# Reordering the set-up stage of a macaron block (FFN, state-space mixer, FFN): row-block accumulation in eight banks, and statistics between two fold stages

**Profile.** One profiled execution on the slowest core, in us unless ns is written; L12 is line 12 of the kernel. 1 busy time (PEld: TensorE's weight loads), 2 busy tenths in 40 slices (PEclk: granted clock), 3 DMA queues, 4 the chain that ended last, 5 costly groups with the idle time before them and its releaser, 6 DMA issues.

```text
span 3974.3 us, 44957 instructions; the slowest of 8 cores (3962.7 to 3974.3 us)
## 1 busy us (share of the span) xinstructions
PE 3827.2 (96%) x16704; PEld 3162.0 (80%) x16704; DVE 1523.8 (38%) x1854; ACT 529.9 (13%) x893; POOL 1366.3 (34%) x1029
## 2 busy tenths in 40 slices
PE   6799989999999999999999999999999999999999
PEld 4588878888888888888885688877778777778888
DVE  3523465424453344532442322442234422452222
ACT  1101111021110212100110110110011200111001
POOL 1344343334332343434400144433334433344443
PEclk9899999999999999999999999999999999999999
DMA  4222212322123221222263122223222421212221
GB/s 152 94 85 85 80 70 81 110 99 106 70 96 117 97 85 70 96 91 85 106 178 105 53 85 91 95 99 129 80 89 87 143 80 75 85 64 106 86 93 76
DMA packets 81844, 374.97 MB, mean 94 GB/s; under 512 B 7648, under 2 KB 13920, under 8 KB 48864
## 3 DMA queue, kind: packets, MB, share of 16 engines
q1 hardware_dynamic: 71488, 352.63, 24.9%
q10 hardware_dynamic: 10144, 19.48, 1.5%
HBM read 344.82 MB, written 27.26 MB: 94 GB/s over the span
## 4 chain that ended last, share of the span: by engine, by line
PE 85%; DVE 8%; DVEq 2%; ACT 1%; DMA 1%; issue 1%; ACTq 0%; SPq 0%
PE ps L473 70%; DVE pool L744 6%; PE ps L435 5%; PE ps L455 5%; DVEq L743 2%; PE ps L426 2%; ACT pool L580 1%; PE ps L522 1%; DVE pool L752 1%; PE ps L447 1%; DMA pool<-wz_r 1%; DMA pool<-pw_w 0%; PE ps L513 0%; DVE pool L748 0%; PE ps L417 0%
## 5 line engine op out<-in xcount | busy, mean ns | idle before, releaser
L473 PE MATMUL ps<-pool 128*128 128x256 f32 (+2 forms) x14336 | 3193.3, 384 | 97.0 <-DVE pool L744 95.3
L473 PEld LDWEIGHTS ps<-pool 128*128 128x128 f32 x14336 | 2720.3, 190 | 571.1 <-issue 132.3
L744 DVE TENSOR_TENSOR pool<-ps,pool 128x512 f32<-128x512 f32 (+2 forms) x924 | 655.6, 710 | 2181.1 <-PE ps L473 2011.4
L395 POOL TENSOR_TENSOR pool<-pool 128x512 f32<-128x512 f32 x256 | 344.8, 1347 | 2494.1 <-DMA pool<-w2s 1316.9
L744 DVE TENSOR_TENSOR pool<-pool 128x528 f32<-128x528 f32 (+2 forms) x692 | 669.1, 967 | 107.7 <-ACT pool L580 47.9
L397 POOL TENSOR_TENSOR pool<-pool 128x512 f32<-128x512 f32 x256 | 342.3, 1337 | 37.0 <-issue 0.9
L400 POOL TENSOR_TENSOR pool<-pool 128x512 f32<-128x512 f32 x256 | 341.9, 1336 | 37.0 <-issue 0.9
L398 POOL TENSOR_TENSOR pool<-pool 128x512 f32<-128x512 f32 x256 | 352.6, 1377 | 0.0
L580 ACT ACTIVATE pool<-pool,smalls_s 128x256 f32<-128x256 f32 (+5 forms) x448 | 243.2, 543 | 314.5 <-DVE pool L744 287.6
L435 PE MATMUL ps<-pool 128*128 128x264 f32 (+2 forms) x1024 | 228.2, 382 | 8.6 <-DMA pool<-wz_r 8.6
L435 PEld LDWEIGHTS ps<-pool 128*128 128x128 f32 x1024 | 195.9, 192 | 37.8 <-issue 9.6
(11 more groups left out here) (35 smaller groups left out, 303.4 us busy)
## 6 DMA issues: line engine op xcount, KB each, us to landing
pool<-w1s SPq DMA_DIRECT2D x128, 1024.0 KB, 7.0
pool<-w2s SPq DMA_DIRECT2D x128, 1024.0 KB, 7.0
pool<-wz_r SPq DMA_DIRECT2D x32, 512.0 KB, 4.8
pool<-ow_r SPq DMA_DIRECT2D x32, 512.0 KB, 3.9
pool<-gate_sc ACTq DMA_DIRECT2D x16, 512.0 KB, 5.8
pool<-x_sc SPq DMA_DIRECT2D x4, 2048.0 KB, 11.0
out_fm<-pool SPq DMA_DIRECT2D x32, 256.0 KB, 9.0
pool<-T_fm SPq DMA_DIRECT2D x3, 2112.0 KB, 9.7
```

What stands on the lines that cost most here:

```text
L395: e.tensor_tensor(out=a(S1), in0=a(A21), in1=a(A22), op=ALU.add)
L473: mm = e.matmul(PS[:, BANK[p] + i, :n], pv(O_W + (2 * (s % 2) + i) * WS + which + k * 128, 128), moving(off_b, off_t, operand, k, n), star ...
L744: return e.tensor_tensor(out=out, in0=a, in1=b, op=op)
```

**Starting point.**

- three runs, us: 3975.77, 3998.47, 4616.06
- median, us: 3998.47
- profiled execution: its own time, us: 3975.85
- profiled execution: span of the slowest core (of 8), us: 3974.3 (3962.7)
- TensorE matmul busy, share of the span: 3827.2 us, 96%
- VectorE, ScalarE, GpSimd busy: 38%, 13%, 34%
- last block of `pw_w` landed, first matmul, us from the start: 32.07, 32.21
- first matmul of the first FFN slot, us from the start: 128.11
- bytes that landed in the first 32 us, from eight stretches of 4 us at 109 to 359 GB/s: about 9.3 MB

**Reference program.**

```python
def _layernorm(x): ...                      # over 1024 channels, eps 1e-5
def ffn(x):  return gelu(x @ w1 + b1) @ w2 + b2          # 1024 -> 4096 -> 1024
def attn(T):
    Tn = T / sqrt(mean(T * T) + 1e-6) * norm_scale
    x, z = split(Tn @ in_w.T + in_b)                     # 1024 each
    xc = depthwise_conv3(x, dw_w) + dw_b                 # along the tokens
    x_conv = xc @ pw_w.T + pw_b
    u = x_conv @ win.T                                   # 64 states, forward and backward
    # h = h * Abar + u * Bbar; y = (h * C) @ wout.T, for both directions
    return T + ((y_f + y_b) * sigmoid(z)) @ out_w.T + out_b

x = x + 0.5 * ffn(layernorm(x))                          # x: 4 x 4096 x 1024, float32
x = x + attn(layernorm(x))
x = x + 0.5 * ffn(layernorm(x))
```

**Change tried.**

`pw_w`'s eight row blocks get a semaphore each, and the first fold stage runs its contraction loop outermost: when block k has landed, its part is added to all eight tiles, each in a bank of its own, and one signal tells that all eight are done. The first token group (2120 KB) is loaded on SyncE's queue behind `pw_w`, and no longer on ScalarE's beside it. VectorE reads the eight tiles out first and then makes the sums of the first norm (before: the other way round). Mean and mean square run on TensorE between the two fold stages. The constant's matmuls move to bank 5, and VectorE reads them out behind the normalization. ScalarE takes the mean out ahead of the second stage's tiles, and the root behind the first of them.

```diff
--- before.py
+++ after.py
@@ -146,7 +146,8 @@
         ONESD = es.enter_context(nc.sbuf_tensor("ones_d", [128, 128], F32))
         PS = es.enter_context(nc.psum_tensor("ps", [128, 8, 512], F32))
         sem = lambda n: es.enter_context(nc.semaphore(n))
-        small_in, pw_in, inx_in, ones = sem("small_in"), sem("pw_in"), sem("inx_in"), sem("ones")
+        small_in, win_in, inx_in, ones = sem("small_in"), sem("win_in"), sem("inx_in"), sem("ones")
+        pw_in = [sem("pw_in%d" % k) for k in range(DC)]
         x_in = [sem("x_in0"), sem("x_in1")]
         w_in, combined = [sem("w_in%d" % i) for i in range(4)], sem("combined")
         side_in = [sem("side_in0"), sem("side_in1")]
@@ -320,9 +321,10 @@
 
             e.dma_start(out=sc(0, NS), in_=ap_smalls).then_inc(small_in, 16)
             e.dma_start(out=pv(P_WIN, 1024).rearrange("p (k n) -> p k n", k=DC),
-                        in_=ap_win.rearrange("(k p) n -> p k n", p=128)).then_inc(pw_in, 16)
+                        in_=ap_win.rearrange("(k p) n -> p k n", p=128)).then_inc(win_in, 16)
             for k in range(DC):
-                e.dma_start(out=pv(P_PW + k * 1024, 1024), in_=ap_pw[k * 128:(k + 1) * 128, :]).then_inc(pw_in, 16)
+                e.dma_start(out=pv(P_PW + k * 1024, 1024), in_=ap_pw[k * 128:(k + 1) * 128, :]).then_inc(pw_in[k], 16)
+            load(0, ap_in)
             for k in range(DC):
                 e.dma_start(out=pv(P_INX + k * 1024, 1024), in_=ap_inx[k * 128:(k + 1) * 128, :]).then_inc(inx_in, 16)
             load_pair(0, 0)
@@ -488,9 +490,7 @@
                     else:
                         e.wait_ge(down_ev, 9 * u + {7: 4, 2: 3, 4: 5, 3: 6}[p])
                 elif q == 0 and t == 0:
-                    if p == 1:
-                        e.wait_ge(con_ev, 1)
-                    e.wait_ge(*{1: (vt_ev, 6), 6: (vt_ev, 8), 5: (var_ev, 1)}[p])
+                    e.wait_ge(*{1: (vt_ev, 6), 6: (vt_ev, 8), 5: (con_ev, 1)}[p])
                 elif q == NP and t == 0:
                     read_out(e, main_after[BANK[p]])
                 elif r in (1, 2):
@@ -504,16 +504,18 @@
                     e.wait_ge(down_ev, 9 * (u - 1) + {1: 7, 6: 8, 5: 9}[p])
 
 
+
             e.wait_ge(ones, 1)
-            e.wait_ge(pw_in, 16 * 9)
-            for d in range(DC):
-                if d >= 4:
-                    e.wait_ge(fold_ev, d - 3)
-                for k in range(DC):
-                    mm = e.matmul(PS[:, d % 4, :128], pv(P_PW + k * 1024 + d * 128, 128), pv(P_WIN + k * 128, 128),
-                                  start=k == 0, stop=k == DC - 1)
-                mm.then_inc(fold_mm, 1)
+            e.wait_ge(win_in, 16)
+            for k in range(DC):
+                e.wait_ge(pw_in[k], 16)
+                for d in range(DC):
+                    mm = e.matmul(PS[:, d, :128], pv(P_PW + k * 1024 + d * 128, 128), pv(P_WIN + k * 128, 128),
+                                  start=k == 0, stop=k == DC - 1, skip_group_check=True)
+            mm.then_inc(fold_mm, 1)
             e.wait_ge(fold_ev, DC)
+            aux(("mean", 0))
+            aux(("msq", 0))
             e.wait_ge(inx_in, 16 * DC)
             for d in range(DC):
                 if d >= 4:
@@ -522,15 +524,13 @@
                     mm = e.matmul(PS[:, d % 4, :384], pv(P_INX + k * 1024 + d * 128, 128), pv(P_WJ + k * 384, 384),
                                   start=k == 0, stop=k == DC - 1)
                 mm.then_inc(fold_mm, 1)
-            e.wait_ge(vt_ev, 5)
+            e.wait_ge(var_ev, 1)
             e.wait_ge(prm_v, 3)
             for k in range(DC):
-                e.matmul(PS[:, 0, :2], pv(P_WT + k * 128, 128), sc(SRC + 2 * k, 2), start=k == 0, stop=False)
+                e.matmul(PS[:, 5, :2], pv(P_WT + k * 128, 128), sc(SRC + 2 * k, 2), start=k == 0, stop=False)
             for k in range(DC):
-                mm = e.matmul(PS[:, 0, :2], pv(P_WIN + k * 128, 128), sc(SPBZ + 2 * k, 2), start=False, stop=k == DC - 1)
+                mm = e.matmul(PS[:, 5, :2], pv(P_WIN + k * 128, 128), sc(SPBZ + 2 * k, 2), start=False, stop=k == DC - 1)
             mm.then_inc(fold_mm, 1)
-            aux(("mean", 0))
-            aux(("msq", 0))
 
             for q in range(NQ):
                 n = half(q)
@@ -648,8 +648,6 @@
                     act(xk(q, m), xk(q, m), AF.Copy, scale=0.5).then_inc(halved, 1)
 
             P = SPRM
-            e.dma_start(out=pv(O_XB[0], DC * GW).rearrange("p (k t) -> p k t", k=DC),
-                        in_=ap_in[:, 0:GW].rearrange("(k p) t -> p k t", p=128)).then_inc(x_in[0], 16)
             e.dma_start(out=pv(P_WOC, 1024), in_=ap_woc).then_inc(woc_in, 16)
             e.wait_ge(small_in, 16)
             act(sc(P + 0), sc(SLOGDT), AF.Exp)
@@ -657,11 +655,12 @@
             e.wait_ge(prm_v, 1)
             act(sc(P + 3), sc(P + 2), AF.Exp, scale=-1.0).then_inc(prm_a, 1)
             squares(0, range(DC))
+            mean_out(0)
             for d in range(DC):
-                e.wait_ge(fold_mm, DC + d + 1)
+                e.wait_ge(fold_mm, d + 2)
                 act(pv(P_VT + d * 384, 384), PS[:, d % 4, :384], AF.Copy).then_inc(vt_ev, 1)
-            mean_out(0)
-            root1(0)
+                if d == 0:
+                    root1(0)
             for q in range(NQ):
                 n = half(q)
                 i, j = ln2_in(q), ln_next(q)
@@ -965,22 +964,22 @@
                 stt(sc(SRC + 2 * k), sc(SDW + 3 * k + 2), sc(SINX + k), sc(SRC + 2 * k), ALU.mult, ALU.add)
                 last = tt(sc(SRC + 2 * k), sc(SRC + 2 * k), sc(SDWB + k), ALU.add)
             last.then_inc(prm_v, 1)
-            sums(0, range(DC))
+            e.wait_ge(fold_mm, 1)
             for d in range(DC):
-                e.wait_ge(fold_mm, d + 1)
-                src = PS[:, d % 4, :128]
+                src = PS[:, d, :128]
                 for j in range(3):
                     ts(pv(P_WJ + d * 384 + j * 128, 128), src, sc(SDW + 3 * d + j), 0.0, ALU.mult, ALU.add)
                 ts(pv(P_WT + d * 128, 128), src, 1.0, 0.0, ALU.mult, ALU.add).then_inc(fold_ev, 1)
+            sums(0, range(DC))
             e.wait_ge(woc_in, 16)
             ts(pv(P_WOC, 1024), pv(P_WOC, 1024), sc(SCP), 0.0, ALU.mult, ALU.add).then_inc(woc_ok, 1)
-            e.wait_ge(fold_mm, 17)
-            ts(sc(SCON, 2), PS[:, 0, :2], 1.0, 0.0, ALU.mult, ALU.add).then_inc(con_ev, 1)
-            tt(sc(SCON + 3), sc(SCON + 1), sc(COL_BBAR), ALU.mult)
             variance(0)
             normalize(0, range(DC))
             combine(O_LNX, O_LNT, 0, half(0), lnt_ok)
             combine(O_LNX, O_LNT, 2, half(0), lnt_ok)
+            e.wait_ge(fold_mm, 10)
+            ts(sc(SCON, 2), PS[:, 5, :2], 1.0, 0.0, ALU.mult, ALU.add).then_inc(con_ev, 1)
+            tt(sc(SCON + 3), sc(SCON + 1), sc(COL_BBAR), ALU.mult)
             for q in range(NQ):
                 n = half(q)
                 i, j = ln2_in(q), ln_next(q)
```

**Outcome.**

| | before | after |
|---|---|---|
| median of all runs, us | 4041.31 (13 runs) | 3966.78 (13 runs) |
| fastest run, us | 3975.77 | 3959.55 |
| profiled execution: its own time / span of the slowest core, us | 3975.85 / 3974.3 | 3966.89 / 3965.3 |
| start of the first FFN slot: core 1 / median of the 8 cores, us | 128.1 / 126.1 | 113.8 / 112.3 |
| from there to the last matmul, median of the cores, us | 3835.4 | 3836.5 |

The account below looks back on a forecast made before the run. TensorE was taken to bound the kernel, with the change acting only on set-up before the first slot. An 18.6 us earlier slot plus some 2.5 us took 21 from 3975.8, giving 3955; stated as 3957 us, range 3940 to 3985.

Parts of the forecast that it names:

- this mechanism: Set-up ahead of the first FFN slot: the norm, about 30 us, moves beside the second fold stage, whose 43.2 us should cover it.
- warm start: First slot: it starts without idle time before it, so its first instructions run faster, saving some 2.5 us more.
- end of the first stage: First fold stage on TensorE: pw_w lands near 26 us, 128 instructions need some 15 us; end at 30 instead of 49.5.
- eight read-outs: VectorE, after the first fold stage ends: eight tiles read out in about 13.5 us, to 43.5.
- sums, beside GpSimd: VectorE, behind the read-outs: 11 us alone, slowed by GpSimd's weight sums from 49.5 on; taken as 17 us, to 60.5.
- statistics: Between the two fold stages, behind the sums: they end at 62.5.
- second stage: Second fold stage, behind the statistics, with the norm beside it: it ends at 106.
- constant: Behind the second fold stage, ahead of the first slot: it ends at 109.5.
- start of the first slot: First FFN slot: starts at about 109.5 us instead of 128.1, a gain of 18.6 us.
- The second weight pair: Weights for the second slot: they come a few us earlier while the slot comes 18 us earlier; slack should just hold.
- The way to the other side: Set-up: serialized, slowed sums cost 25 us, pw_w no earlier, second weight pair stalls the second slot; 3985 us, no chance given.

**Why the prediction was wrong in size, though right in kind.**

**The main cause of the measured gain is the norm, moved beside the second fold stage.** With that alone the first FFN slot started at 98.9 us in the median of the cores, against 126.1 before: 27.2 us. The prediction named this mechanism, and it held.

**What took half of it back is VectorE's work between the two stages.** The whole change started the slot at 112.3 us, 13.4 later than the norm alone. Between its two fold stages TensorE waited 32.5 us on the slowest core, where it waited 2.0 before and 2.0 with the norm alone. Three things stand in that wait, as runs showed:

- Row blocks finish all eight tiles together, so all eight read-outs (13.4 us) come behind the last matmul. Tile by tile, seven of them ran beside it. With row blocks added to the moved norm, the first matmul came 9.1 us earlier and the slot started 4.3 us later.
- The sums of the norm, 11.0 us, stood in the wait for `pw_w` before, where they cost nothing. Behind the read-outs they are on the path: putting them back ahead made the slot start 6.0 us earlier with the tokens behind `pw_w`, and 15.0 us earlier with the tokens beside it.
- Behind the read-outs they also ran beside GpSimd's weight sums and took 18.2 us. With the weights loaded later they took 11.04 us and the slot started 8.3 us earlier, 7.2 of it from this.

The fourth part, tokens behind `pw_w` on one queue, gave 5.9 us back with the sums behind the read-outs, and cost 3.1 us with the sums ahead of them, which then wait for the tokens.

**The steps of the sum.** The prediction put the slot 18.6 us earlier, plus 2.5 us for a warm start, 21 in all. Measured on the slowest core: 14.3 and 0.1. Step by step, on that core:

| step | predicted, us | measured, us |
|---|---|---|
| end of the first stage | 30 | 32.6 |
| eight read-outs | 13.5 | 13.4 |
| sums, beside GpSimd | 17 | 18.8 |
| statistics | 2 | 3.5 |
| second stage | 43.5 | 41.3 |
| constant | 3.5 | 4.1 |
| start of the first slot | 109.5 | 113.8 |
| saved by a warm clock in the slot | 2.5 | 0.1 |

Four steps were mis-sized. The end of the first stage was put 2.6 us too early: the last block of `pw_w` landed at 26.6 us, near the 26 forecast, but TensorE's 128 instructions took 16.65 us from the first block on and not 15. The sums beside GpSimd were priced from six operations averaging 1.41 us from one to the next, two of which ran before GpSimd began; those beside it followed one another every 1.7 us, in that trace and in the one after. (Its row shows only the operations that began before 115 us; all 24 of them took 26.4 us.) The other two are misreadings of the clock. The statistics follow a long idle time that the prediction itself had put there, and so ran at a granted clock of 0.50; it priced them from a trace in which TensorE was warm. And that a slot with no idle time ahead of it would start warm did not hold: 32 matmuls of two columns stood just ahead, and the clock fell behind them as it had behind idle time. With those 32 moved ahead of the statistics the slot's first 56 instructions took 12.5 us and not 15.4.

Of the other terms, the read-outs held within 0.1 us, the constant within 0.6, and the second stage was 2.2 us shorter than forecast: it was priced from core 1 of the kernel before, where it took 43.2 us, against 41.5 on six of the other seven cores. That the sum came within 4.3 us of the slot's start is in part this error standing against the others. The second weight pair was not late: from the start of the first slot to the 449th instruction behind it (four slots) it took 103.5 us after the change and 103.6 before, medians of the cores. The way to the other side (25 us of sums, `pw_w` no earlier, a late weight pair) did not happen: the sums took 18.8 us, the first stage ended 16.9 us earlier, and the pair came in time.

**The time before was mis-set too, and this puts the forecast further from the measured ratio than any term of the sum.** The prediction subtracted 21 us from 3975.8, the fastest run, and forecast 3957. The median after, 3966.8, lies inside its range. But the median before was 4041.3, and 3957 would be a gain of 2.1% of that, which no term of the sum carried; the measured ratio is 0.6% below one. The interval of that ratio, 16 to 31 us, does hold the 21, and lies above the 13.8 us that the two profiles show, so that the ratio agrees with the 21 is luck: on the way to the first slot the 21 were 13.8. The runs of before that the ratio uses scatter from 3975.8 to 3998.8 us, those of after only from 3959.6 to 3967.4. That scatter goes with the granted clock: in a later series of the kernel before, the runs of 3992 to 4000 us had two to six cores at a mean granted clock of 0.981 to 0.984, and in those of 3978 to 3983 us every core had 0.986 or more. Why the runs of the whole change scatter less stays open.

**What was not seen.** The prediction compared the change with the kernel before as a whole and never with its own best part. From its own rows the norm alone could be worked out: read-outs done before 51.5, second stage 43, slot near 100. It would have shown some 27 us, and the remaining parts as a loss.

**What to carry to other kernels.**

Split a change into its parts and sum each one alone: here one reordering gave 27.2 us and the rest took 13.4 back. Starting an engine's work earlier can gain nothing when the consumer can only start at its end: here accumulating all tiles in step turned overlapped read-outs into a serial tail, so ask when the first result comes out, not when the first operand goes in. Work that sits in an unavoidable wait (the sums, while weights land) is free only there; moved behind it, it came onto the path here, and cost more where another engine's phase ran beside it.

**What the runs showed of the hardware.**

- VectorE operations that read two operands from SBUF slow down beside GpSimd operations that read two operands from SBUF, and GpSimd's slow down as well. 14 of VectorE's took 18.2 us with the weight sums beside them and 11.04 without, each single one 1.60 us instead of 0.71; GpSimd's took 1.54 to 1.73 us and not 1.26. Read-outs from PSUM did not change beside the weight sums, nor did the weight sums beside them: 1.21 us for three read-outs and 1.26 for one weight sum, in the run with the sums ahead of the read-outs and the tokens behind `pw_w` (core 0):

```profile
48.61 1.21 DVE L747 TENSOR_SCALAR pool<-ps,smalls_s 128x128 f32<-128x128 f32 x3
...
50.12 1.26 POOL L402 TENSOR_TENSOR pool<-pool 128x512 f32<-128x512 f32 x1
```

  The Trainium skill, page "SBUF — State Buffer", section "Who interferes with whom", says that a VectorE instruction with two SBUF inputs contends with a GpSimd instruction that reads SBUF; the two pairs of figures agree.
- 32 matmul instructions of two columns, back to back for 4.1 us, did not keep TensorE's clock up: the granted clock behind them was 0.50, and the 56 instructions behind them took 15.4 us in the median of the cores instead of 12.5 (14.3 with the norm alone moved, where the same 32 stood ahead of the slot). The statistics behind 32 us of idle time took 1.22 us for the first two instructions instead of 0.69.
- Taking 2.1 MB of tokens from ScalarE's queue and putting them behind `pw_w` let the first matmul start at 14.4 us and not at 24.0, and the tokens landed at 32.4 and not at 18.2 (row blocks in both kernels, medians of the cores). One transfer's gain is the other's loss.
